# Expert layer: rows gathered per tile, results scattered to token order, and weights in 4 KB runs

### What is the reference?

```python
def rmsnorm(x, w):
    var = jnp.mean(jnp.square(x), axis=-1, keepdims=True)
    return x * jax.lax.rsqrt(var + EPS) * w

def moe(x, gate_w, w1, w3, w2):            # x: 1024 x 256
    logits = xt @ gate_w                   # 256 x 8
    topv, topi = jax.lax.top_k(logits, TOPK)      # TOPK = 2
    probs = jax.nn.softmax(topv, axis=-1)
    w = jnp.zeros_like(logits)
    for kk in range(TOPK):
        w = w + jax.nn.one_hot(topi[:, kk], E, dtype=logits.dtype) * probs[:, kk:kk + 1]
    out = jnp.zeros_like(xt)
    for e in range(E):                     # E = 8, F = 512
        h = jax.nn.silu(xt @ w1[e]) * (xt @ w3[e])
        out = out + w[:, e:e + 1] * (h @ w2[e])
    return out

h = hidden_states + attn_out
out = h + moe(rmsnorm(h, norm2_w), gate_w, w1, w3, w2)
```

### Which lines change?

- The buffer in slot order and its zeroing are gone. The normalised rows are written twice to a DRAM buffer `given` in token order (once per choice), and each tile of 128 rows is gathered from it by one indirect transfer on GpSimd's queue, four tiles deep.
- For that each slot needs the number of the choice that it holds. Sixteen bf16 products of one-hot lane marks with tile marks turn "slot of a choice" into "choice of a slot".
- Each tile's result is scattered to `made` in token order, unused slots to rows of their own; behind the loop eight plain loads on two queues bring the results back.
- Weights are buffered four deep, results three deep. The expert numbers are worked out before the slots.
- w1, w3 and w2 are loaded with neighbouring rows on one partition ("(p c)" for "(c p)"), runs of 4 KB. The stationary blocks of w1 and w3 then take every fourth column of a row, and the turned rows every second number.
- The logits have the gate weights as the stationary side (8 columns) and 512 tokens as the moving one, and are then turned. The gate is loaded ahead, in the normalising stage.

```diff
-        loaded, cleared, zeroed, blank = st.sem("loaded"), st.sem("cleared"), st.sem("zeroed"), st.sem("blank")
-        zero = st.sb("zero", [P, D])
+        loaded, cleared = st.sem("loaded"), st.sem("cleared")
         block = st.block()
...
-            each = core.by_slot.shape[0] // P
-            sp.dma_start(core.by_slot.rearrange("(p n) d -> p n d", p=P),
-                         zero[:, :].unsqueeze(1).to_broadcast([P, each, D])).then_inc(zeroed, 16)
-            sp.wait_ge(zeroed, 16)
 
...
+class Slots:
+
+
+    def __init__(self, nc, experts):
+        self.tiles = 2 * TOK // P + experts - 1
+        rows = 1 + 2 * TOK
+        self.given = nc.dram_tensor("given", (rows, D), F32, kind="Internal").ap()
+        self.made = nc.dram_tensor("made", (rows + self.tiles * P, D), F32, kind="Internal").ap()
...
-    WDEEP = 3
-    by_slot, out_by_slot = core.by_slot, core.out_by_slot
+    WDEEP, XDEEP, YDEEP = 4, 4, 3
...
+        def load(sp):
+            sp.dma_start(gate[:, :, :], gate_d.rearrange("(c p) e -> p c e", p=P)).then_inc(gate_in, 16)
+            sp.dma_start(wcol[:, :], norm2_d.rearrange("(p c) -> p c", p=P)).then_inc(wcol_in, 16)
+
+        normalise(core, u, "rms", 1e-5, weight_dram=norm2_d, ahead=load, keep=rows)
         block = st.block()
+
+        def all_stored(eng):
+            for n in range(YDEEP):
+                eng.wait_ge(stored[n], 16 * ((TILES - n + YDEEP - 1) // YDEEP))
+
+        def fetch(eng, t):
+            eng.dma_start(back[:, t, :, :], made[1:1 + N * P, :].rearrange("(k t p) d -> t p k d", k=K, t=NT)[t]).then_inc(fetched[t], 16)
...
+            for k in range(K):
+                sp.dma_start(given[1 + k * TOK:1 + (k + 1) * TOK, :].rearrange("(t p) d -> p t d", p=P),
+                             rows[:, :, :]).then_inc(rows_saved, 16)
+            sp.dma_start(given[0:1, :], rows[0:1, 0, :]).then_inc(rows_saved, 16)
             sp.wait_ge(table_ready, 1)
...
-                    sp.dma_start(up[:, d, i, :, :], w[bass.ds(e, 1)].rearrange("a (c p) f -> p (a c) f", p=P)).then_inc(up_in[d], 16)
-                if j == 0:
-                    sp.wait_ge(scattered, 16 * K * NT)
-                sp.dma_start(xin[:, d, :], by_slot[j * P:(j + 1) * P, :]).then_inc(x_in[d], 16)
+                    sp.dma_start(up[:, d, i, :, :], w[bass.ds(e, 1)].rearrange("a (p c) f -> p (a c) f", p=P)).then_inc(up_in[d], 16)
                 if j >= WDEEP:
                     sp.wait_ge(down_done, j - WDEEP + 1)
-                sp.dma_start(dn[:, d, :, :], w2_d[bass.ds(e, 1)].rearrange("a (c p) f -> p (a c) f", p=P)).then_inc(dn_in[d], 16)
-                if j >= WDEEP + 1:
-                    store(j - WDEEP - 1)
-            for j in range(TILES - WDEEP - 1, TILES):
-                store(j)
+                sp.dma_start(dn[:, d, :, :], w2_d[bass.ds(e, 1)].rearrange("a (p c) f -> p (a c) f", p=P)).then_inc(dn_in[d], 16)
+            all_stored(sp)
+            for t in range(0, NT, 2):
+                fetch(sp, t)
...
-            for k in range(K):
-                for t in range(NT):
-                    nc.gpsimd.indirect_dma_start(out=by_slot[:, :], out_offset=bass.IndirectOffsetOnAxis(slot_u[:, k, t:t + 1], 0),
-                                                 in_=rows[:, t, :], in_offset=None).then_inc(scattered, 16)
-            for n in range(2):
-                pool.wait_ge(stored[n], 16 * ((TILES - n + 1) // 2))
-            for t in range(NT):
-                for k in range(K):
-                    nc.gpsimd.indirect_dma_start(out=back[:, k, t, :], out_offset=None, in_=out_by_slot[:, :],
-                                                 in_offset=bass.IndirectOffsetOnAxis(slot_u[:, k, t:t + 1], 0)
-                                                 ).then_inc(fetched[K * t + k], 16)
...
+            def gather(j):
+                nc.gpsimd.indirect_dma_start(out=xin[:, j % XDEEP, :], out_offset=None, in_=given[:, :],
+                                             in_offset=bass.IndirectOffsetOnAxis(of_slot[:, j:j + 1], 0)).then_inc(x_in[j % XDEEP], 16)
+
+            def scatter(j):
+                nc.gpsimd.indirect_dma_start(out=made[:, :], out_offset=bass.IndirectOffsetOnAxis(to_row[:, j:j + 1], 0),
+                                             in_=y[:, j % YDEEP, :], in_offset=None).then_inc(stored[j % YDEEP], 16)
+
+            pool.wait_ge(rows_saved, 16 * (K + 1))
+            pool.wait_ge(index_ready, 1)
+            for j in range(XDEEP):
+                gather(j)
+            pool.wait_ge(row_ready, 1)
+            for j in range(TILES):
+                if j + XDEEP < TILES:
+                    pool.wait_ge(x_turned, j + 1)
+                    gather(j + XDEEP)
+                pool.wait_ge(y_saved, j + 1)
+                scatter(j)
...
+            act.wait_ge(logits_done, 1)
+            nc.scalar.activation(flat[:, 0:SEQ], ps[0:E, UP, :], ACT.Identity).then_inc(flat_ready[0], 1)
...
+            V.tensor_scalar(slot_tile[:, :], slot[:, :], 1.0 / P, -0.498046875, ALU.mult, ALU.add)
+            settle(dve)
+            V.tensor_scalar(slot_tile[:, :], slot_tile[:, :], MAGIC, None, ALU.add)
+            settle(dve)
+            V.tensor_scalar(slot_tile[:, :], slot_tile[:, :], MAGIC, None, ALU.subtract)
+            settle(dve)
+            V.scalar_tensor_tensor(slot_lane[:, :], slot_tile[:, :], -float(P), slot[:, :], ALU.mult, ALU.add)
+            V.tensor_tensor(in_tile[:, :, :], tile_number[:, :].unsqueeze(1).to_broadcast([P, N, TILES]),
+                            slot_tile[:, :].unsqueeze(2).to_broadcast([P, N, TILES]), ALU.is_equal)
+            settle(dve)
+            V.tensor_scalar(named[:, :, 0, :], in_tile[:, :, :], first[:, :], None, ALU.mult)
+            V.tensor_tensor(named[:, :, 1, :], in_tile[:, :, :], choice[:, :].unsqueeze(2).to_broadcast([P, N, TILES]), ALU.mult)
+            for n in range(N):
+                V.tensor_scalar(in_lane[:, n, :], lane[:, :], slot_lane[:, n:n + 1], None, ALU.is_equal).then_inc(named_ready, 1)
+            dve.wait_ge(named_done, 1)
+            lanes, choices = ps[:, DOWN + 1, BANK // 2:BANK // 2 + TILES], ps[:, DOWN + 1, BANK // 2 + TILES:BANK // 2 + 2 * TILES]
+            V.tensor_copy(chosen_by[:, :], choices)
+            settle(dve)
+            V.scalar_tensor_tensor(of_slot[:, :], chosen_by[:, :], float(P), lanes, ALU.mult, ALU.add).then_inc(index_ready, 1)
+            V.scalar_tensor_tensor(unused[:, :], lanes, 0.0, own[:, :], ALU.is_equal, ALU.mult)
+            V.scalar_tensor_tensor(row_of[:, :], chosen_by[:, :], float(P), lanes, ALU.mult, ALU.add)
+            settle(dve)
+            V.tensor_tensor(to_row[:, :], row_of[:, :], unused[:, :], ALU.add).then_inc(row_ready, 1)
...
-            for t in range(NT):
+            for b in range(BATCH):
                 for c in range(DC):
-                    last = mm3(nc, ps[:, DOWN, t * E:(t + 1) * E], core.xt(c, t * P, P), (gate_hi[:, c, :], gate_lo[:, c, :]),
+                    last = mm3(nc, ps[0:E, UP + b, :], (gate_hi[:, c, :], gate_lo[:, c, :]), core.xt(c, b * SEQ, SEQ),
                                start=c == 0, stop=c == DC - 1)
-            last.then_inc(logits_done, 1)
+                last.then_inc(logits_done, 1)
+            for b in range(BATCH):
+                pe.wait_ge(flat_ready[b], 1)
+                for t in range(TPB * b, TPB * (b + 1)):
+                    last = T.transpose(ps[:, DOWN, t * E:(t + 1) * E], flat[:, t * P:(t + 1) * P], core.ident[0:E, 0:E])
+            last.then_inc(logits_turned, 1)
...
+            for n in range(N):
+                pe.wait_ge(named_ready, n + 1)
+                last = T.matmul(ps[:, DOWN + 1, BANK // 2:BANK // 2 + 2 * TILES], in_lane[:, n, :],
+                                named[:, n, :, :].rearrange("p i j -> p (i j)"), start=n == 0, stop=n == N - 1)
+            last.then_inc(named_done, 1)
...
-                    last = T.transpose(ps[:, TURNED + j % 2, c * P:(c + 1) * P], xin[:, j % WDEEP, c * P:(c + 1) * P],
+                    last = T.transpose(ps[:, TURNED + j % 2, c * P:(c + 1) * P], xin[:, j % XDEEP, :].rearrange("q (p c) -> q c p", c=DC)[:, c, :],
...
-                            last = T.matmul(ps[:, UP + 2 * (j % 2) + i, f * P:(f + 1) * P], up[:, d, i, c, f * P:(f + 1) * P],
+                            last = T.matmul(ps[:, UP + 2 * (j % 2) + i, f * P:(f + 1) * P], up[:, d, i, c, :].rearrange("p (m f) -> p f m", f=FC)[:, f, :],
```

More of the change, by code:

```diff
@@ L112, in _ @@
             sp.wait_ge(loaded, 16)
-            sp.wait_ge(blank, 1)
-            each = core.by_slot.shape[0] // P
-            sp.dma_start(core.by_slot.rearrange("(p n) d -> p n d", p=P),
-                         zero[:, :].unsqueeze(1).to_broadcast([P, each, D])).then_inc(zeroed, 16)
-            sp.wait_ge(zeroed, 16)
         @block.gpsimd
         def _(pool):
-            nc.gpsimd.memset(zero[:, :], 0.0).then_inc(blank, 1)
             for m in (core.ident, core.ident_bf, core.causal, core.window):
```

(171 more changed lines are left out.)

### Where does the old version spend its time?

The page is one execution under the profiler, slowest core; times in us unless marked ns, Lnnn a source line. Parts: engine busy times, 40 slices in busy tenths (PEclk is TensorE's granted clock), DMA queues, the critical chain, the costliest instruction groups (busy, mean ns, idle before and its releaser), DMA issues. The chain is left out here.

```text
span 2669.5 us, 42991 instructions
## 1 busy us (share of the span) xinstructions
PE 2064.6 (77%) x12325; PEld 1669.6 (63%) x12325; DVE 1508.1 (56%) x4032; ACT 1204.0 (45%) x3382; POOL 648.5 (24%) x908
## 2 busy tenths in 40 slices
PE   1689988487458869998658759999998775988985
PEld 1566666377447756666547647777777554777773
DVE  5788874111357678886401145555554535777873
ACT  1145553011147525555211146767666324766761
POOL 0133332200224323334110010000001202544541
PEclk9799999699679879999779979999999888999998
DMA  2000010477211010001067610000000012111201
GB/s 68 26 26 24 26 35 15 152 256 239 61 40 32 10 45 23 27 24 32 5 228 251 195 44 13 12 12 12 23 8 25 0 42 48 33 41 25 48 1 38
DMA packets 134598, 151.15 MB, mean 57 GB/s; under 512 B 15764, under 2 KB 98616, under 8 KB 134456
## 3 DMA queue, kind: packets, MB, share of 16 engines
q1 hardware_dynamic: 131384, 141.08, 17.4%
q0 software_dynamic: 3072, 8.39, 1.0%
HBM read 108.93 MB, written 14.29 MB: 46 GB/s over the span
## 5 line engine op out<-in xcount | busy, mean ns | idle before, releaser
L1840 POOL TENSOR_TENSOR prob<-prob,share 128x256 f32<-128x256 f32 (+3 forms) x384 | 253.9, 666 | 284.7 <-DVE share L1975 279.6
L896 POOL TENSOR_TENSOR prob<-prob,share 128x128 f32<-128x128 f32 (+3 forms) x256 | 184.3, 720 | 354.5 <-DVE share L941 354.1
L1887 ACT ACTIVATE prob<-ps,shift 128x256 f32<-128x256 f32 (+3 forms) x384 | 191.6, 499 | 45.3 <-DVE shift L1968 38.8
L1448 DVE TENSOR_TENSOR h<-gated,ps 128x512 f32<-128x512 f32 x46 | 31.6, 687 | 319.2 <-ACT gated L1372 319.2
L1983 DVE TENSOR_TENSOR pt_lo<-ps,pt_hi 128x256 fp32r<-128x256 f32 (+3 forms) x384 | 173.5, 452 | 65.7 <-ACT pt_hi L1898 56.4
L1898 ACT ACTIVATE pt_hi<-ps 128x256 fp32r<-128x256 f32 (+3 forms) x384 | 157.5, 410 | 101.3 <-PE ps L2062 98.7
L998 ACT ACTIVATE pt_hi<-ps 128x128 fp32r<-128x128 f32 (+3 forms) x256 | 112.4, 439 | 189.1 <-PE ps L1053 189.1
L2062 PE MATMUL ps<-ident,prob 128*128 128x128 f32 x864 | 163.3, 280 | 40.0 <-DVE pt_lo L1983 29.6
L1968 DVE TENSOR_REDUCE shift<-ps 128x1 f32<-128x256 f32 (+3 forms) x384 | 171.8, 447 | 35.4 <-PE ps L2052 34.6
L1504 PE MATMUL ps<-xt,up 128*128 128x128 f32 x1472 | 182.9, 286 | 0.0
L1042 PE MATMUL ps<-kt,qt 128*128 (+4 forms) x512 | 182.0, 438 | 0.0
(11 more groups left out here) (425 smaller groups left out, 5822.4 us busy)
## 6 DMA issues: line engine op xcount, KB each, us to landing
up<-in_L_ffn_w SPq DMA_DIRECT2D x92, 512.0 KB, 5.4
dn<-in_L_ffn_w SPq DMA_DIRECT2D x46, 512.0 KB, 4.2
queries_in<-u SPq DMA_DIRECT2D x96, 128.0 KB, 2.3
xin<-by_slot SPq DMA_DIRECT2D x46, 128.0 KB, 5.8
out_by_slot<-y SPq DMA_DIRECT2D x46, 128.0 KB, 4.1
keys_in<-u SPq DMA_DIRECT2D x80, 64.0 KB, 2.0
at<-in_L_ffn_wq SPq DMA_DIRECT2D x32, 128.0 KB, 2.2
vg_hi<-v_hi SPq DMA_DIRECT2D x16, 256.0 KB, 2.7
```

The costliest lines, as they stand in the source:

```text
L896: nc.gpsimd.tensor_tensor(prob[:, d, 0:keys(n)], prob[:, d, 0:keys(n)], share[:, d, :].to_broadcast([P, keys(n)]), ALU.mult).then_inc(p_no ...
L1840: nc.gpsimd.tensor_tensor(prob[:, d, 0:keys], prob[:, d, 0:keys], share[:, d, :].to_broadcast([P, keys]), ALU.mult).then_inc(p_normed, 1)
L1887: nc.scalar.activation(prob[:, n % PDEEP, 0:keys], ps[:, SB + n % SDEEP, 0:keys], ACT.Exp, bias=shift[:, n % SDEEP, :], accum_out=total[:, ...
```

### How long did it take before?

| | |
|---|---|
| median of 3 runs | 2679.83 us |
| the profiled execution's own time | 2671.2 us |
| its span | 2669.5 us |
| TensorE busy | 2064.6 us, 77% |
| VectorE busy | 1508.1 us, 56% |
| ScalarE busy | 1204.0 us, 45% |
| GpSimd busy | 648.5 us, 24% |
| first expert stage, first scatter to last sum | 483.3 to 707.7 us |
| its loop (507 to 690 us): TensorE busy, mean granted clock, DMA share, rate | 139.2 us, 0.93, 0.70, 226 GB/s |
| best of 40 slices of 560 to 640 us in the loop (2 us each) | up to 359 GB/s, most of the busy ones 307 to 347 |
| its scatters (483 to 507 us): TensorE busy, DMA share, rate | 0.0 us, 0.40, 139 GB/s |

### What was expected?

It took each tile's wait for token rows, loaded on the weights' queue, to bound the loop with TensorE. Savings of 2 x (33 + 20 + 11) + 10 = 138 us from 2679.8 gave 2542, taken as 2550 us; range 2515 to 2640.

### Did it help?

Change in run time: +0.49%.

The changed kernel takes 2694.91 us (2687.2 to 2699.01, 16 runs) against 2681.47 us before (2670.99 to 2693.14, 16 runs): ratio 1.0049, 95% interval 1.0037 to 1.0061. It is slower by half a per cent, although every part of both expert stages but the loop became shorter.

What follows compares the result with a forecast made beforehand.

Steps and rivals of the forecast that it cites:

- the strongest way to the other side: Upward products: stationary blocks reading every fourth element double a weight load; tile 9.1 us, loop 212 us, about 2685 us; held unlikely.
- the rival: Expert loop: doubled weight loads take 32 upward pairs from 3.7 to about 7 us, eating the other gains; held unlikely.
- TensorE's own 5.75 us a tile: Expert loop: with token rows gathered on GpSimd's queue, TensorE alone sets the pace; 33 us saved per stage.
- 6.1 us a tile: Expert loop: TensorE's 5.75 us with DMA traffic allowed for; 143 us a loop against 176.
- 5.4 us a tile: Expert loop's transfers: 1.83 MB a tile at the best slices' 340 GB/s, so they nearly bind too.
- 20 us saved ahead of each loop: Before each expert loop: one gather replaces 16 scatters; slot naming's 6 us is given back by gate load and logits.
- about 4 was assumed: Before the loop: the one gather that replaces 16 scatters takes about 4 us.

### Why was the prediction wrong?

**The main cause.** The change made each weight load of w1 and w3 read every fourth fp32 of a row, and that halves the pace of the upward products. A pair of load and product goes from 3.57 / 32 = 0.112 us to 7.45 / 32 = 0.233 us. With the stationary blocks alone made contiguous again (w2's rows left unmatched, so for its time only), the changed kernel took 2519.11 us, 0.9377 of the kernel before, instead of 1.0049: 6.7%, or some 180 us. That agrees with 46 tiles times the 3.88 us (7.45 - 3.57) that each upward group grew, 178 us, and with the two loops in the traces, 435.6 us together with the stride and 262.2 without. The rest of the change shortened the kernel by some 170 us (2690.2 us before to 2519.87 with the whole layout taken back, in the same set of runs; 151 us between their profiled executions). The two nearly cancel, and what is left is the measured slowdown of half a per cent.

**Where the prediction failed.** It held that doubled weight loads were the strongest way to the other side, and gave that way 2685 us with a tile of 9.1 us; the runs showed 2694.9 us and 9.41 us. So the rival's mechanism was right and its size nearly so (its own terms, two loops of 36 us more against 2 x 31 + 10 us saved, give 2680). The step that failed is a term of the sum: it let the loop run at TensorE's own 5.75 us a tile, with 3.57 us of upward products, and so put the price of the strided weight loads at nothing. Measured were 7.45 us of upward products and 9.41 us a tile. It called such a slowdown unlikely without any row of a strided weight load in the trace, forecast 2550 us, and ended its range at 2640. It had noted itself that loads and products ran at an equal pace, so that a slower load could not hide; that meant the whole forecast rested on one unmeasured price.

A row of the kernel before bears out the equal pace. In its routing, weight loads of 128 columns (float32r in the source, f32 in the profile) serve only 8 moving columns each, so that the load sets the pace:

```profile
466.07 0.37 PE L36 MATMUL ps<-gate_hi,xt_hi 128*128 128x8 f32 x1 [4.82 <-DVE gate_lo L1388]
466.30 0.35 PE L37 MATMUL ps<-gate_hi,xt_lo 128*128 128x8 f32 x1
466.51 0.35 PE L38 MATMUL ps<-gate_lo,xt_hi 128*128 128x8 f32 x1
```

They follow each other every 0.213 us at a granted clock of 0.50 (466.07 to 475.47), an estimated 0.107 us at full clock, beside 0.112 us for a pair in the upward group. The contiguous load had almost no slack to lose.

**The loop without the stride.** The prediction read that the loop was bound by the token rows, which came on the weights' queue and landed just as their turn started, two tiles to a round of 14.5 us. The runs agree: with rows gathered on GpSimd's queue, deeper buffers and contiguous blocks, TensorE had no idle time between tiles from the third on, and the first stage's loop took 130.6 us (478.16 to 608.74) against 176.0. Which of the queue and the deeper buffers freed it was not separated. It expected 6.1 us a tile and measured was 5.52; that term alone was 0.58 x 46 = 27 us too high. Of the 0.58 us, 0.35 were set aside for DMA traffic that cost TensorE nothing, and 0.23 came from adding up durations (1.89 us for the downward group) where the groups overlap (the next one starts 1.73 us later).

**The transfers.** It put them at 5.4 us a tile, nearly binding. With the layout taken back the DMA engines were 91% busy at 317 GB/s between 500 and 600 us while TensorE never waited, so they came close but did not bind. The 4 KB runs brought nothing: 2519.11 us with them, 2519.87 us without. TensorE was the bound in both, and the DMA engines were no less busy with them (94% at 318 GB/s).

**Ahead of and behind the loop.** Forecast were 20 us saved ahead of each loop, 11 behind it, and 10 at the start of the program. In the changed kernel's first stage they were 18.5, 10.0 and 10.6. One gather takes the place of 16 scatters; its rows reach TensorE at 475.61, 6.3 us after its issue at 469.35, where about 4 was assumed. The three totals held within 2 us each.

**The price of the stride, and a rule beside it.** In the changed kernel with every second column the upward group took 3.76 us, with every fourth 7.45, with neighbouring columns 3.57. A 16-byte stretch of a row serves four, two or one of the values in these three cases, and nearly all of the price comes between two and one. The Trainium skill, page "SBUF — State Buffer", section "Door 1: The DMA port swizzle", describes 16-byte cachelines and says that at least two hits per line are needed to absorb the access latency. By that rule the second and the third case should part, and the runs agree (1.05 and 2.09 times the contiguous time). The same passage says that a stride of up to four fp32 is free; for TensorE's weight loads the runs show otherwise, and the measurement decides.

**What stays open.** The runs tell that the strided read of the stationary side costs, not whether the bound is the line count as such: steps of three or wider than four, other types, and strides on the moving side were not tried. The 170 us that the rest of the change saved were not taken apart by runs of their own: rows on another queue, deeper buffers, scattered results and the routing stayed together in every run.

### What carries over to other kernels?

Where weight loads and products run at an equal pace, as 128-column fp32 blocks with 128 moving columns did here, a slowdown of the load is paid nearly in full. A layout that gives the transfers longer runs at the price of interleaved stationary columns should be priced first. Here a block that used two fp32 values of every 16 bytes made its upward products take 5% longer, and one that used a single value made them take 109% longer than contiguous columns. Longer DMA runs were worth nothing where TensorE's timeline had no idle time. And when a sum rests on one unmeasured price that the path would pay in full, the range must reach to where the rival ends.

### What did the runs show of the hardware?

- An fp32 weight load with a step of four values made a pair of load and product take 0.233 us instead of 0.112 at a granted clock of 0.99 to 1.00; a step of two only 0.118 us (3.76 / 32). Between these steps the cost does not grow in proportion.
- The weight load's own duration does not show this well. In the turns (the transposes of the token rows), loads with a step of two lasted 196 ns against 141 contiguous (medians), yet the step of two slowed the upward stream by 5% only. The pace of a long stream is the measure, not the mean of one.
- With the layout taken back, GpSimd issued a gather and a scatter for every tile, 33.4 us busy in 100, and the DMA engines were 91% busy, without a measurable effect on TensorE: the upward group took 3.57 us, as in the kernel before, and the tile stayed at 5.52 us throughout that stretch.
- One line of source that differs only in its index expression moved the kernel by 7% (ratios of 1.0049 and 0.9377), while the group's number of instructions, their shapes and their types stayed the same in the profile. Only the mean of one and the pace tell such a change.
